# Another written-out order of the steps on TensorE, ScalarE, VectorE and GpSimd, in a fused adaLN block

## The chip, the cores and the metric

The kernel runs on one core of a Trainium2 chip. The metric is the device time of one execution in microseconds (us). Before the change it was 386.11 us, the median of three runs (385.97 to 387.96).

## The reference, cut to what matters

Two batches of 512 tokens with 256 channels go through a gated recurrent attention block with an MLP, and then through a mixture of experts. All is float32.

```
mod = silu(c) @ wmod                      # 6 rows of 256 per batch: sa, ca, ga, sb, cb, gb
h = layernorm(x) * (1 + ca) + sa
h1 = layernorm(h) * ln1w + ln1b           # inside the block
xc = silu(causal depthwise conv(h1, 4 taps) + cb)
q, k = l2norm(h1 @ Wq), l2norm(h1 @ Wk); v = layernorm(h1 @ Wv) per head of 16
u = sigmoid(xc @ Wig + big) * k * v; gamma = sigmoid(xc @ Wg + bg)
mem[t] = gamma[t] * mem[t-1] + u[t]       # scan over the tokens
out = groupnorm(layernorm(mem) * q) * gnw + gnb, times sigmoid(xc @ Wog + bog)
h = h + out @ Wo;  h2 = layernorm(h)
x = x + ga * (h + (silu(h2 @ Wgate) * (h2 @ Wval)) @ Wout)     # hidden size 1024
h3 = layernorm(x) * (1 + cb) + sb
w = top 4 of softmax(h3 @ gate.T) over 16 experts
x = x + gb * (sum_e w_e * glu_e(h3) + glu_shared(h3))          # expert size 176, shared 352
```

## The kernel before

Channels lie on the 128 partitions (two halves, c = 0 and 1) and the 512 tokens of one batch along the free dimension; for the layernorms over channels, tokens lie on the partitions instead, and TensorE transposes between the two. Every weight and every moving operand is split in a high part and a low part (`_hi`, `_lo`, both fp32r), and a product is three passes: hi x hi, lo weight x hi, hi weight x lo.

The program is written out for each engine as a list of named steps, one string per engine (lines 79 to 118), read by `plan` (line 121). A name such as `up.0.3` is a step, a batch and an index. Each engine runs its own string from left to right, in order, and nothing reorders it at run time. A step begins with waits on semaphores (`wait_ge`), and everything behind it in the string waits too. Only the strings set the order of the work; the semaphores make every order right that does not deadlock.

What the names mean, by engine:

- TensorE: `warm`, `ones`, `scale`, `shift`, `gate`, `chan` make the modulation from `c` and `wmod` (lines 1173 to 1230); `shift.1` waits for the first `wmod` chunk, `gate` and `chan.0/1` for the second, `chan.2` for the third. `t1`, `t2`, `t3` are transposes to channels (line 1161), `tw`, `tm` back to tokens (line 1168). `q, k, v, ig, ga, og, wo` are products with the small weights (`small`, lines 1133 to 1155). They wait for `wsm_ready`, a count of low parts that GpSimd has made, in the order q, k, ig, v, ga, og, o. `ssk, ssv, u, mem, oc, vo` are products with a block matrix that take means per head. `up.b.f` is one of 8 chunks of the MLP's first product (lines 1337 to 1361), 12 matmuls: its gate half waits for `silu_done`, its value half for `prod_done`, both of the chunk before. `down.b.f` (lines 1328 to 1335) is 6 matmuls. `eup`, `edown` (lines 1388 to 1429) are the same for a tile of 128 expert channels.
- ScalarE: `wsm.m` makes the high part of a small weight (line 483) from a chunk that a DMA brings, `rstd` is a rsqrt (line 497), as are `rk, rv, rm, ro`; `h1hi, h1, h2hi, h2, h3` evict transposes with scale and bias; `silu, hid, esilu, ehid` serve the MLP and the experts; `ehigh.q` makes the high part of the expert weights of tile q (line 678). A table of functions is loaded again (line 459) each time that rsqrt and silu steps alternate.
- VectorE: `var0, scaled0, shifted, var1, hn1` are the two first layernorms, `conv` the convolution, `xlo, h1lo, h2lo, h3lo, hidlo, elo` low parts, `mem` the scan, `o1, sqe, gated` the norms behind it, `prod` and `egated` the gating, `sum3, gated3, plus_x, var3, hn3` the chain between the MLP and the experts (lines 980 to 1002), `lgsub, topk` the routing, `modg`, `gbc` tiny steps on the modulation (lines 831 to 840 and 876), `scaled` a halving of the parameters.
- GpSimd: `wsm.m` low part of a small weight (line 378), `vcentre` takes the mean per head out of the weight of v (it waits for VectorE's `vsum`), `chunkhi`, `chunk` high and low part of an MLP weight chunk, `sqq, sqk, sqv` squares, `rstd` a rsqrt, `elow.q` the low part of the expert weights (line 428).

The DMAs are issued by SyncE from a list of its own (lines 282 to 353) that is not part of the change; some of its waits are on counts (`chunk_split`, `moe_ready`) that the other engines raise. Behind the last step of each string stand fixed loops for the rest of the experts (line 1451 on TensorE), which the change leaves as they are.

Of the kernel before, what the change touches and what calls it, by code (L numbers as in the profile page):

```python
# [88 lines left out]
SCALAR_PLAN = """
    rstd.0.0.0 rstd.0.0.1 shift.1 gate.0 rstd.0.1.0 rstd.0.1.1 wsm.0 wsm.1 gate.1 h1hi.0.0 h1hi.0.1 h1.0.0 h1.0.1 wsm.2  # L90
    wsm.3 wsm.4 q.0 wsm.5 xconv.0 sqk.0 sqv.0 ig.0 rk.0 rv.0 ga.0 wsm.6 h1hi.1.0 h1hi.1.1 h1.1.0 h1.1.1 sqm.0 og.0 rm.0
    q.1 sqo.0 k.1 ro.0 v.1 gated.0 xconv.1 wo.0 ig.1 ga.1 rk.1 h2hi.0.0 h2hi.0.1 h2.0.0 h2.0.1 rv.1 silu.0.0 og.1
    silu.0.1 sqm.1 hid.0.0 rm.1 hid.0.1 silu.0.2 hid.0.2 sqo.1 silu.0.3 ro.1 silu.0.4 gated.1 hid.0.3 ehigh.0.0 wo.1
    silu.0.5 hid.0.4 silu.0.6 hid.0.5 silu.0.7 hid.0.6 h2hi.1.0 h2.1.0 hid.0.7 h2hi.1.1 h2.1.1 acc.0 silu.1.0 hid.1.0
    ehigh.0.1 silu.1.1 hid.1.1 ehigh.0.2 silu.1.2 hid.1.2 silu.1.3 silu.1.4 hid.1.3 hid.1.4 h3.0 silu.1.5 ehigh.0.3
    hid.1.5 exp.0 silu.1.6 esilu.0.0 esilu.0.1 ehid.0.0 silu.1.7 esilu.0.2 hid.1.6 hid.1.7 ehid.0.1 ehigh.0.4 acc.1
    ehid.0.2 esilu.0.3 ehid.0.3 esilu.0.4 ehigh.0.5 ehid.0.4 ehigh.0.6 ehigh.0.7 esilu.0.5 h3.1 esilu.0.6 ehid.0.5
    ehigh.0.8 ehid.0.6 exp.1 esilu.0.7 ehid.0.7 ehigh.0.9
"""

VECTOR_PLAN = """
    var0.0.0 var0.0.1 scaled0.0.0 scaled0.0.1 shifted.0.0 shifted.0.1 var1.0.0 var1.0.1 hn1.0.0 scaled hn1.0.1 var0.1.2
    modc vsum h1lo.0.0 h1lo.0.1 conv.0.0 conv.0.1 xlo.0.0 scaled0.1.2 xlo.0.1 shifted.1.2 var1.1.2 a1.0 hn1.1.2 uk.0
    uv.0 gamma.0 mem.0 h1lo.1.0 h1lo.1.1 conv.1.0 o1.0 osig.0 sqe.0 conv.1.1 gated.0 outlo.0 xlo.1.0 xlo.1.1 wo.0
    var2.0 a1.1 hn2.0 uk.1 h2lo.0 uv.1 prod.0.0 gamma.1 mem.1 prod.0.1 osig.1 hidlo.0.0 o1.1 hidlo.0.1 prod.0.2 sqe.1
    hidlo.0.2 prod.0.3 gated.1 outlo.1 hidlo.0.3 prod.0.4 wo.1 hidlo.0.4 prod.0.5 var2.1 hidlo.0.5 prod.0.6 hn2.1
    modg.0 hidlo.0.6 prod.0.7 hidlo.0.7 h2lo.1 prod.1.0 prod.1.1 hidlo.1.0 sum3.0 gated3.0 hidlo.1.1 prod.1.2 plus_x.0
    hidlo.1.2 var3.0 modg.1 prod.1.3 hn3.0 prod.1.4 hidlo.1.3 hidlo.1.4 prod.1.5 hidlo.1.5 lgsub.0 topk.0 prod.1.6 wt.0
    h3lo.0 egated.0.0 egated.0.1 prod.1.7 elo.0.0 hidlo.1.6 hidlo.1.7 egated.0.2 elo.0.1 egated.0.3 sum3.1 elo.0.2
    gated3.1 elo.0.3 plus_x.1 var3.1 egated.0.4 hn3.1 elo.0.4 egated.0.5 h3lo.1 egated.0.6 elo.0.5 lgsub.1 elo.0.6  # L110
    topk.1 egated.0.7 elo.0.7 gbc wt.1
"""
# [1411 lines left out]
```

## Time and profile before

| | |
|---|---|
| median of three runs | 386.11 us |
| the profiled execution | 386.52 us |
| its span, first to last instruction | 384.7 us |
| mean granted TensorE clock | 0.996 |
| busy: TensorE, its weight loads | 369.8 us (96%), 286.4 us (74%) |
| busy: VectorE, ScalarE, GpSimd | 250.4 us (65%), 200.0 us (52%), 109.5 us (28%) |
| DMA | 34.81 MB, mean 90 GB/s |

The profile is of one execution. Matmuls are pipelined: a 128x512 matmul in fp32r is shown as some 0.39 us but the next one starts 0.23 us behind it. So a TensorE that is busy to the full still does one such matmul per 0.23 us. A pause in a row is the engine's idle time before an instruction, with what ended it. "PE" is TensorE, "PEld" its weight loads, "DVE" VectorE, "ACT" ScalarE, "POOL" GpSimd.

### The profile page before, as it was taken

The page shows a single profiled execution, that of the slowest core. Times are in us where ns is not written, and L with a number is a line of the kernel's source. Part 1 is how long each engine was busy: PE and PEld are TensorE (multiplying, and loading weights), DVE is VectorE, ACT ScalarE, POOL GpSimd, SP SyncE. Part 2 cuts the span into 40 slices and gives each one's busy share as a digit, 9 for nine tenths or more (in the row PEclk, how much of TensorE's full clock was granted, in tenths as well). Part 3 has the DMA queues.
Part 4 walks back from the last instruction along what each step waited for, and adds up shares of the span by engine and source line. Part 5 has one row for each costly group of instructions (what it writes and reads, how often), then busy time and mean ns, then how long its engine had stood idle before and what let it go on. Part 6 is the DMA issues. An engine that isn't in the chain of part 4 may idle for free.

```text
span 384.7 us, 4582 instructions
## 1 busy us (share of the span) xinstructions
PE 369.8 (96%) x1590; PEld 286.4 (74%) x1590; DVE 250.4 (65%) x443; ACT 200.0 (52%) x314; POOL 109.5 (28%) x94
## 2 busy tenths in 40 slices
...
GB/s 231 359 9 0 55 55 166 0 0 0 84 96 2 41 0 3 124 45 69 177 70 113 204 97 95 95 109 141 122 111 95 95 97 123 54 68 148 126 84 55
DMA packets 18759, 34.81 MB, mean 90 GB/s; under 512 B 2576, under 2 KB 6032, under 8 KB 18736
## 3 DMA queue, kind: packets, MB, share of 16 engines
...
q8 instruction: 13, 0.21, 0.2%
...
## 4 chain that ended last, share of the span: by engine, by line
PE 84%; ACT 5%; DVE 5%; DMA 2%; issue 1%; POOL 1%; SPq 1%; DVEq 0%; ACTq 0%
PE ps L1391 12%; PE ps L1392 12%; PE ps L1393 12%; PE ps L1428 5%; PE ps L1424 5%; PE ps L1425 5%; PE ps L1343 4%; PE ps L1348 4%; PE ps L1344 4%; PE ps L1111 3%; PE ps L1128 3%; PE ps L1112 3%; DMA w<-in_wmod 2%; PE ps L1146 2%; PE ps L1147 1%
## 5 line engine op out<-in xcount | busy, mean ns | idle before, releaser
L367 POOL TENSOR_TENSOR wsm_lo<-w,wsm_hi 128x768 fp32r<-128x768 f32 (+1 forms) x40 | 70.2, 1758 | 238.3 <-ACT wsm_hi L689 219.5
L1391 PE MATMUL ps<-b_hi,wsm_hi 128*128 128x512 f32 x200 | 79.3, 396 | 0.1
L1392 PE MATMUL ps<-b_hi,wsm_lo 128*128 128x512 f32 x200 | 78.9, 395 | 0.0
L1393 PE MATMUL ps<-b_lo,wsm_hi 128*128 128x512 f32 x200 | 78.9, 394 | 0.0
L701 ACT ACTIVATE a_hi<-w 128x512 fp32r<-128x512 f32 x50 | 31.6, 631 | 86.5 <-DVE w L1055 83.6
L1051 DVE TENSOR_TENSOR w<-w,gate_b 128x512 f32<-128x512 f32 x44 | 41.7, 948 | 39.6 <-ACT w L695 39.6
L1060 DVE TENSOR_TENSOR a_lo<-w,a_hi 128x512 fp32r<-128x512 f32 x50 | 38.8, 777 | 30.0 <-ACT a_hi L701 30.0
L695 ACT ACTIVATE w<-ps 128x512 f32<-128x512 f32 x50 | 29.9, 597 | 38.9 <-PE ps L1393 38.6
L1391 PEld LDWEIGHTS ps<-b_hi,wsm_hi 128*128 128x128 f32 x200 | 37.7, 188 | 9.2 <-issue 0.6
L1393 PEld LDWEIGHTS ps<-b_lo,wsm_hi 128*128 128x128 f32 x200 | 37.7, 188 | 8.8
L1392 PEld LDWEIGHTS ps<-b_hi,wsm_lo 128*128 128x128 f32 x200 | 37.7, 188 | 8.7
L1055 DVE TENSOR_TENSOR w<-w,ps 128x512 f32<-128x512 f32 x50 | 34.4, 687 | 14.3 <-PE ps L1393 10.8
L1424 PE MATMUL ps<-a_hi,wsm_hi 128*128 128x512 f32 x96 | 38.1, 397 | 0.0
L1425 PE MATMUL ps<-a_hi,wsm_lo 128*128 128x512 f32 x96 | 37.9, 395 | 0.0
L1428 PE MATMUL ps<-a_lo,wsm_hi 128*128 128x512 f32 x96 | 30.2, 395 | 0.2 <-DVE a_lo L1060 0.2
L689 ACT ACTIVATE wsm_hi<-w 128x768 fp32r<-128x768 f32 x33 | 27.5, 834 | 3.6 <-PE ps L1128 3.2
L1343 PE MATMUL ps<-b_hi,wff_hi 128*128 128x512 f32 x64 | 27.2, 424 | 0.0
L1344 PE MATMUL ps<-b_hi,wff_lo 128*128 128x512 f32 x64 | 25.2, 393 | 0.0
L459 ACT ACT_TABLE_LOAD x17 | 21.8, 1283 | 1.0 <-PEq L1518 0.7
L1428 PEld LDWEIGHTS ps<-a_lo,wsm_hi 128*128 128x128 f32 x96 | 18.0, 188 | 4.8 <-DVE a_lo L1060 0.7
L1425 PEld LDWEIGHTS ps<-a_hi,wsm_lo 128*128 128x128 f32 x96 | 18.1, 189 | 4.1
L1424 PEld LDWEIGHTS ps<-a_hi,wsm_hi 128*128 128x128 f32 x96 | 18.1, 188 | 4.1
...
## 6 DMA issues: line engine op xcount, KB each, us to landing
w<-in_wmoe SPq DMA_DIRECT2D x33, 384.0 KB, 3.2
...
```

What stands on the lines that cost most here:

```text
L367: return nc.gpsimd.tensor_tensor(lo, raw, f32(hi), ALU.subtract)
L1051: nc.vector.tensor_tensor(first[:, j, :], W[b][1][:, j, :], gate_b[b][:, n % GATES, :], ALU.mult).then_inc(s(f"mprod{b}"), 1)
L1055: nc.vector.tensor_tensor(W[b][3][:, j, :], first[:, j, :], up_bank, ALU.mult).then_inc(s(f"mgated{b}"), 1)
L1060: nc.vector.tensor_tensor(a_lo[b][:, j, :], W[b][3][:, j, :], f32(a_hi[b][:, j, :]), ALU.subtract).then_inc(s(f"mlo{b}"), 1)
L1343: mm(out, wff_hi[:, k, o:o + P], b_hi[b][:, k, :], start=k == 0, stop=False)
L1344: mm(out, wff_lo[:, k, o:o + P], b_hi[b][:, k, :], start=False, stop=False)
L1391: mm(bank, mgu(wsm_hi, slot, k, which), b_hi[b][:, k, :], start=k == 0, stop=False)
L1392: mm(bank, mgu(wsm_lo, slot, k, which), b_hi[b][:, k, :], start=False, stop=False)
L1393: last = mm(bank, mgu(wsm_hi, slot, k, which), b_lo[b][:, k, :], start=False, stop=k == KC - 1)
L1424: mm(PS[2 * b][:, m, :], mdn(wsm_hi, slot, m), a_hi[b][:, j, :], start=i == 0, stop=False)
L1425: mm(PS[2 * b][:, m, :], mdn(wsm_lo, slot, m), a_hi[b][:, j, :], start=False, stop=False)
L1428: last = mm(PS[2 * b][:, m, :], mdn(wsm_hi, slot, m), a_lo[b][:, j, :], start=False, stop=False)
```

## The change

The four strings are replaced by four others with the same steps in another order. Nothing else differs. The new order was made with two assumptions on what steps cost: tiny VectorE steps are blocked by GpSimd, and transposes are half work. Below are the new strings' parts that differ from the old ones (minus lines before, plus lines after).

```diff
 TENSOR_PLAN
-    warm.2 ones scale shift.0 shift.1 gate.0 gate.1 chan.0 chan.1 t1.0.0 t1.0.1 chan.2 q.0 qlo.0 k.0 klo.0 v.0 ig.0
+    ones warm.2 scale shift.0 gate.0 gate.1 chan.0 chan.1 shift.1 t1.0.0 t1.0.1 chan.2 q.0 k.0 qlo.0 klo.0 v.0 ig.0
     iglo.0 ssk.0 ssv.0 ga.0 t1.1.2 u.0 og.0 mem.0 q.1 qlo.1 oc.0 k.1 klo.1 vo.0 v.1 wo.0 ig.1 tw.0 iglo.1 ga.1 ssk.1
-    t2.0 ssv.1 og.1 up.0.0 u.1 up.0.1 mem.1 up.0.2 down.0.0 oc.1 up.0.3 vo.1 up.0.4 down.0.1 down.0.2 wo.1 up.0.5 tw.1
-    down.0.3 up.0.6 down.0.4 up.0.7 t2.1 down.0.5 down.0.6 down.0.7 up.1.0 up.1.1 tm.0 up.1.2 down.1.0 down.1.1 up.1.3
-    down.1.2 up.1.4 t3.0 down.1.3 up.1.5 logits.0 down.1.4 up.1.6 wt.0 up.1.7 eup.0.0 eup.0.1 eup.0.2 edown.0.0
-    down.1.5 down.1.6 down.1.7 eup.0.3 tm.1 edown.0.1 eup.0.4 edown.0.2 edown.0.3 eup.0.5 t3.1 edown.0.4 eup.0.6
-    logits.1 eup.0.7 edown.0.5 edown.0.6 wt.1
+    t2.0 og.1 ssv.1 up.0.0 u.1 up.0.1 up.0.2 mem.1 up.0.3 oc.1 down.0.0 vo.1 up.0.4 down.0.1 wo.1 down.0.2 tw.1
+    down.0.3 up.0.5 down.0.4 up.0.6 t2.1 up.0.7 down.0.5 up.1.0 down.0.6 down.0.7 down.1.0 tm.0 up.1.1 up.1.2 down.1.1
+    up.1.3 t3.0 up.1.4 down.1.2 logits.0 down.1.3 up.1.5 up.1.6 wt.0 up.1.7 down.1.4 down.1.5 down.1.6 eup.0.0 down.1.7
+    eup.0.1 tm.1 eup.0.2 edown.0.0 eup.0.3 edown.0.1 eup.0.4 edown.0.2 edown.0.3 eup.0.5 t3.1 eup.0.6 edown.0.4
+    logits.1 eup.0.7 edown.0.5 wt.1 edown.0.6
 SCALAR_PLAN (first part)
-    rstd.0.0.0 rstd.0.0.1 shift.1 gate.0 rstd.0.1.0 rstd.0.1.1 wsm.0 wsm.1 gate.1 h1hi.0.0 h1hi.0.1 h1.0.0 h1.0.1 wsm.2
-    wsm.3 wsm.4 q.0 wsm.5 xconv.0 sqk.0 sqv.0 ig.0 rk.0 rv.0 ga.0 wsm.6 h1hi.1.0 h1hi.1.1 h1.1.0 h1.1.1 sqm.0 og.0 rm.0
+    rstd.0.0.0 rstd.0.0.1 gate.0 wsm.0 rstd.0.1.0 wsm.1 rstd.0.1.1 shift.1 h1hi.0.0 h1hi.0.1 h1.0.0 h1.0.1 wsm.2 wsm.3
+    gate.1 wsm.4 q.0 xconv.0 sqk.0 sqv.0 ig.0 rk.0 rv.0 ga.0 wsm.5 h1hi.1.0 h1hi.1.1 h1.1.0 h1.1.1 sqm.0 og.0 rm.0 q.1
...
+    silu.0.1 hid.0.0 sqm.1 hid.0.1 silu.0.2 rm.1 silu.0.3 sqo.1 ro.1 hid.0.2 gated.1 silu.0.4 wo.1 hid.0.3 hid.0.4
+    ehigh.0.0 ehigh.0.1 silu.0.5 hid.0.5 silu.0.6 hid.0.6 h2hi.1.0 silu.0.7 h2.1.0 h2hi.1.1 h2.1.1 silu.1.0 hid.0.7
+    hid.1.0 acc.0 ehigh.0.2 silu.1.1 hid.1.1 silu.1.2 silu.1.3 hid.1.2 h3.0 silu.1.4 hid.1.3 exp.0 hid.1.4 silu.1.5
...
 VECTOR_PLAN
-    var0.0.0 var0.0.1 scaled0.0.0 scaled0.0.1 shifted.0.0 shifted.0.1 var1.0.0 var1.0.1 hn1.0.0 scaled hn1.0.1 var0.1.2
-    modc vsum h1lo.0.0 h1lo.0.1 conv.0.0 conv.0.1 xlo.0.0 scaled0.1.2 xlo.0.1 shifted.1.2 var1.1.2 a1.0 hn1.1.2 uk.0
-    uv.0 gamma.0 mem.0 h1lo.1.0 h1lo.1.1 conv.1.0 o1.0 osig.0 sqe.0 conv.1.1 gated.0 outlo.0 xlo.1.0 xlo.1.1 wo.0
+    var0.0.0 var0.0.1 scaled0.0.1 scaled0.0.0 shifted.0.0 scaled shifted.0.1 var1.0.0 var1.0.1 hn1.0.0 hn1.0.1 vsum
+    var0.1.2 modc h1lo.0.0 h1lo.0.1 conv.0.0 conv.0.1 xlo.0.0 xlo.0.1 scaled0.1.2 shifted.1.2 var1.1.2 a1.0 uk.0
+    hn1.1.2 uv.0 gamma.0 mem.0 conv.1.0 h1lo.1.0 h1lo.1.1 osig.0 o1.0 sqe.0 conv.1.1 gated.0 outlo.0 xlo.1.0 xlo.1.1
+    wo.0 var2.0 a1.1 hn2.0 gamma.1 uk.1 h2lo.0 uv.1 prod.0.0 mem.1 hidlo.0.0 prod.0.1 modg.1 prod.0.2 modg.0 o1.1
+    hidlo.0.1 osig.1 sqe.1 gbc prod.0.3 gated.1 hidlo.0.2 outlo.1 hidlo.0.3 prod.0.4 wo.1 hidlo.0.4 var2.1 prod.0.5
+    hn2.1 hidlo.0.5 prod.0.6 hidlo.0.6 prod.0.7 h2lo.1 hidlo.0.7 prod.1.0 hidlo.1.0 sum3.0 gated3.0 prod.1.1 plus_x.0
+    hidlo.1.1 var3.0 prod.1.2 hn3.0 prod.1.3 hidlo.1.2 hidlo.1.3 lgsub.0 prod.1.4 topk.0 hidlo.1.4 prod.1.5 hidlo.1.5
...
 POOL_PLAN
-    wsm.0 wsm.1 vcentre rstd.1.0 wsm.2 wsm.3 wsm.4 chunkhi.0 rstd.1.1 wsm.5 wsm.6 chunk.0 chunkhi.1 sqq.0 chunk.1
-    chunkhi.2 chunkhi.3 chunk.2 sqq.1 chunk.3 sqv.1 chunkhi.4 chunk.4 sqk.1 chunkhi.5 rstd.0.2 elow.0 chunk.5 rstd.1.2
-    elow.1 elow.2 rstd.0.3 elow.3 elow.4 elow.5 rstd.1.3 elow.6 elow.7
+    wsm.0 vcentre wsm.1 rstd.1.0 chunkhi.0 wsm.2 wsm.3 chunkhi.1 chunk.0 rstd.1.1 wsm.4 wsm.5 chunk.1 chunkhi.2 sqq.0
+    chunk.2 chunkhi.3 sqq.1 wsm.6 chunk.3 chunkhi.4 sqk.1 sqv.1 chunkhi.5 chunk.4 chunk.5 rstd.0.2 elow.0 elow.1
+    rstd.1.2 elow.2 rstd.0.3 elow.3 elow.4 elow.5 rstd.1.3 elow.6 elow.7
```

## Rows read from the trace of the kernel before

**Rows 1.** The page's head.
```profile
span 384.7 us, 4582 instructions
```

**Rows 2.** Sums by stretch: length, busy of five units, granted clock, DMA share, GB/s.
```profile
0.00:16.40 16.40, 13.88 (x58) 9.11 (x58) 10.23 (x36) 8.06 (x19) 3.11 (x22) 1.00 0.87 292
16.40:78.80 62.40, 56.55 (x212) 38.43 (x213) 50.93 (x96) 53.09 (x82) 38.27 (x33) 0.97 0.18 58
78.80:182.30 103.50, 103.50 (x461) 80.98 (x460) 69.42 (x137) 56.24 (x88) 16.76 (x12) 1.00 0.14 43
182.30:205.00 22.70, 20.72 (x102) 16.35 (x101) 20.58 (x46) 13.35 (x19) 8.85 (x6) 1.00 0.33 105
205.00:384.70 179.70, 175.17 (x760) 141.48 (x759) 99.25 (x132) 69.23 (x108) 42.48 (x23) 1.00 0.36 109
```

**Rows 3.** Waits of TensorE: sum in us, times, longest.
```profile
PE ps L1161 <- DVE w L759: 2.8, 2, 1.6
...
PE ps L1290 <- ACT w L468: 1.6, 2, 1.3
PE ps L1307 <- DVE w L921: 1.4, 2, 1.0
PE ps L1111 <- ACT a_hi L624: 1.3, 1, 1.3
```

**Rows 4.** The line that loads small weights, its first issue alone.
```profile
L286 SPq DMA_DIRECT2D w<-in_wsm x1: 613/613/613, 5.2 to 5.2; - x1
...
DMA to landing us min/median/max: 8.1/8.1/8.1
```

**Rows 5.** Timeline of the start: start, duration, engine, line, operation, count, pause.
```profile
8.51 1.88 PE L1199 MATMUL ps<-w,cB 128*128 128x512 f32 x4
...
12.43 0.30 ACT L467 ACTIVATE rr<-mv,const 128x2 f32<-128x2 f32 x1 [0.27 <-DVE mv L754]
...
13.78 1.14 ACT L488 ACTIVATE wsm_hi<-w 128x512 fp32r<-128x512 f32 x2
...
13.93 0.73 DVE L759 TENSOR_SCALAR w<-hm,mv,rr 128x256 f32<-128x256 f32 x2
...
16.46 0.76 PE L1146 MATMUL ps<-a_hi,wsm_hi 128*128 128x512 f32 x1 [0.24 <-ACT a_hi L505]
...
20.20 3.81 POOL L367 TENSOR_TENSOR wsm_lo<-w,wsm_hi 128x512 fp32r<-128x512 f32 x3
...
23.67 0.40 PE L1111 MATMUL ps<-a_hi,wsm_hi 128*128 128x512 f32 x1
```

**Rows 6.** Sums by stretch, two short ones around q.0.
```profile
16.50:19.80 3.30, 3.30 (x8) 2.65 (x9) 3.19 (x12) 3.21 (x6) 2.54 (x5) 0.50 0.74 270
20.00:23.30 3.30, 3.30 (x16) 2.69 (x15) 3.19 (x5) 2.76 (x5) 3.30 (x4) 1.00 0.02 6
```

**Rows 7.** Timeline: tm.1 on TensorE and hn3.1 on VectorE.
```profile
174.50 1.03 PE L1168 MATMUL ps<-mats_sb,w 128*128 128x128 f32 x8
...
183.94 2.92 DVE L759 TENSOR_SCALAR w<-hm,mv,rr 128x256 f32<-128x256 f32 x4 [0.52 <-POOL rr L425]
```

**Rows 8.** Groups of instructions on VectorE: busy us, mean ns of one.
```profile
L971 DVE TENSOR_TENSOR w<-w,ps 128x512 f32<-128x512 f32 x16 | 10.9, 682 | 9.1 <-PE ps L1348 8.9
...
L983 DVE TENSOR_TENSOR hm<-hm,ps 128x1024 f32<-128x1024 f32 x2 | 2.4, 1216 | 0.1
L994 DVE TENSOR_TENSOR hm<-hm,w 128x1024 f32<-128x1024 f32 x2 | 2.4, 1214 | 0.0
```

**Rows 9.** The line of the experts' low part: ns at least, median, at most.
```profile
L1060 DVE TENSOR_TENSOR a_lo<-w,a_hi x50: 680/693/2320, 164.8 to 377.5; 128x512 fp32r<-128x512 f32 x50
```

**Rows 10.** Timeline: hn2.1 and t2.1, hn3.0 and t3.0.
```profile
116.90 1.38 DVE L759 TENSOR_SCALAR w<-hm,mv,rr 128x256 f32<-128x256 f32 x4 [0.65 <-POOL rr L425]
...
119.09 1.04 PE L1161 MATMUL ps<-mats_sb,w 128*128 128x128 f32 x8
...
141.63 1.38 DVE L759 TENSOR_SCALAR w<-hm,mv,rr 128x256 f32<-128x256 f32 x4
...
143.27 0.93 PE L1161 MATMUL ps<-mats_sb,w 128*128 128x128 f32 x7
```

More of the change, by code:

```diff
@@ L92 @@
[L92 to L96, printed above, removed]
@@ L97 @@
-    ehid.0.2 esilu.0.3 ehid.0.3 esilu.0.4 ehigh.0.5 ehid.0.4 ehigh.0.6 ehigh.0.7 esilu.0.5 h3.1 esilu.0.6 ehid.0.5
-    ehigh.0.8 ehid.0.6 exp.1 esilu.0.7 ehid.0.7 ehigh.0.9
+    rstd.0.0.0 rstd.0.0.1 gate.0 wsm.0 rstd.0.1.0 wsm.1 rstd.0.1.1 shift.1 h1hi.0.0 h1hi.0.1 h1.0.0 h1.0.1 wsm.2 wsm.3
+    gate.1 wsm.4 q.0 xconv.0 sqk.0 sqv.0 ig.0 rk.0 rv.0 ga.0 wsm.5 h1hi.1.0 h1hi.1.1 h1.1.0 h1.1.1 sqm.0 og.0 rm.0 q.1
+    sqo.0 wsm.6 k.1 ro.0 v.1 gated.0 xconv.1 wo.0 ig.1 ga.1 rk.1 h2hi.0.0 h2hi.0.1 h2.0.0 h2.0.1 rv.1 og.1 silu.0.0
```

13 lines of the change are left out of this document (6 added, 7 removed).

## The prediction

> **What bounds the kernel now.** I read the sums by stretch first [rows 1, 2]. The reader is to see that TensorE is the bound almost everywhere. From 78.8 to 182.3 us it is busy for all of 103.5 us, and from 205 us to the end for 175.2 of 179.7, the rest being the tail. Order can therefore change only three things: the start, the single-batch attention (16.4 to 78.8 us, 5.9 us of pauses), and the stretch 182.3 to 205 us (2.0 us of pauses). Next the waits of TensorE [rows 3]: rsqrt chains of ScalarE, the o1 step of VectorE, the gated output, and 2.8 us before two transposes (t2.0 about 1.2, t3.1 1.6). In the attention stretch VectorE and ScalarE are busy for 51 and 53 of 62.4 us, so a delay there moves everything behind it. Behind 78.8 us TensorE has no slack to give back: each pause that a new order makes is added to the end.
>
> The code of the steps does not change, so no instruction is added or removed (the few words on VectorE's tiny steps and the transposes name assumptions behind the order, and nothing that runs); the steps that the plans list end at about 205 us, and the fixed loops behind them stay. The sum is made against the profiled execution: 386.52 us, of which 384.7 is the span; the median of the three runs is 0.41 us lower.
>
> **The start (SCALAR_PLAN, VECTOR_PLAN, TENSOR_PLAN).** ScalarE's `wsm.0` now stands ahead of `rstd.0.1.0`, and `wsm.1` ahead of `rstd.0.1.1`. `wsm.0` reads a weight chunk issued at 5.2 us that lands 8.1 us later, at 13.3 [rows 4]. Before, `rstd.0.1.0` ran at 12.43 and `wsm.0` at 13.78 without waiting [rows 5]. Now `rstd.0.1.0` is queued behind a wait that ends at 13.3: wsm.0 to 13.9, rstd to 14.4, wsm.1 to 15.0, `rstd.0.1.1` to 15.5. The second hn1 of VectorE (0.73 us) ends at 16.2 and `t1.0.1` starts at 16.3 in place of 14.8. TensorE's `shift.1` (1.88 us [rows 5]) goes from the pause before the second wmod chunk to behind `chan.1`: it runs from 14.1 to 15.9 and fits under that wait, so it costs nothing more; without the wait it would cost 1.7 us by itself. The first matmul of q.0 goes from 16.46 to about 17.9 us: +1.5.
>
> Against this stands the clock. From 16.5 to 19.8 us the granted clock was 0.50, which is the 1.2 GHz level; before it TensorE had done two-column products and short transposes; from 20 us it is 1.00 [rows 6]. q.0 ran 8 matmuls 0.427 us apart in place of 0.233. With shift.1's full products just before, I take q.0 at full clock: 8 x 0.194 = 1.6 us won. That part is bounded from both sides: 0 if the clock is low anyway, 1.6 if not.
>
> What is late next is GpSimd. Its order is now wsm.0, vcentre, wsm.1, rstd.1.0, chunkhi.0, wsm.2, wsm.3. vcentre waits for vsum, which VectorE does behind the late hn1 (16.2 to 17.1); then 1.2, 1.3, 1.35, 1.04, 1.3 and 1.3 us give 24.6 for the fourth low part, which v.0 waits for. Before, v.0 began at 23.67, and the three low parts ended at 24.0 [rows 5]. So TensorE, though full clock saved it 1.6 us, begins v.0 0.9 us later. VectorE begins its two convolutions (3.16 us each) 1.5 us later, and scaled0.1.2 now stands behind xlo.0.1, where 0.6 us of waiting is no longer filled: var1.1.2 ends at 33.8 for 31.4. `hn1.1.2` goes behind `uk.0`, away from the chain that reached it, and wins 0.9 us back, since its run was stretched to 2.3 us. `wsm.4` on GpSimd and `wsm.5` on ScalarE come later too; og.0 then waits until about 42.3. Carried on with the same durations, VectorE ends conv.0.1 at 26.7, xlo.0.1 28.7, scaled0 30.3, shifted 32.0, var1 33.8, a1 35.0, uk 36.3, hn1 37.7, uv 40.4 (39.1 before), gamma 41.1, mem 43.4 (42.7 before). ScalarE's sqm.0 is 0.8 late, og's tanh 1.1, and the o1 pair 1.0 to 1.5 by the one engine or the other. I take +1.4 us at oc.0, near the upper, because each wait that is entered anew costs some 0.1 us; the bounds are 0 and +3.0 (both delays in full, low clock).
>
> From oc.0 to t2.0 the chain is the same one with the same neighbours: 0, bounds -0.5 and +0.5. That GpSimd does chunk.4 and chunk.5 ahead of rstd.0.2 costs nothing: 2 x 2.4 us end near 69.3, and var2.0 ends behind 69.6 + 1.4. In exchange chunk.5 leaves the place behind elow.0.
>
> **The MLP of both batches.** TensorE is saturated, so I looked at each new neighbour pair. A product step is 0.68 us on VectorE [rows 8] and a copy or silu 0.6 on ScalarE; one `up` is 12 matmuls, 2.8 us, one `down` 1.4.
> og.1 now runs before ssv.1, so the rsqrt chain of v gets its input 2.8 us later and u.1 waits 0.3 us. up.0.2 directly behind up.0.1, with hidlo.0.0 ahead of prod.0.1: 0.2. oc.1 at 12.0 us behind u.1 with o1.1 ready at 13.0: 0.2.
> t2.1: hn2.1 ended at 118.3 and t2.1 began at 119.1 [rows 10]. In the new order t2.1 stands 2.8 us earlier on TensorE, one `up` less before it, while var2.1 stands behind hidlo.0.4 and its rstd on GpSimd behind two elow (1.85 us each): +0.5.
> up.1.0 stands right behind down.0.5, with h2lo.1 still being made: +0.35.
> t3.0: hn3.0 ended at 143.0, t3.0 began at 143.3 [rows 10]; from tm.0 on TensorE did 12.6 us of other work. Now it is three ups and a down, 9.8 us. What has to be done in that time is sum3 1.22, gated3 1.22, plus_x 1.21 [rows 8], var3 1.8, rstd 1.35, hn3 1.4, with prod.1.1 and hidlo.1.1 between and handing over: 10.4 us. modg.1 (1.5 us) has gone from there. +0.65.
> Sum of these: 2.2 us. The bounds are 0 (all fit) and +5.
>
> **The experts' start.** t3.1 had a pause of 1.62 us, and edown.0.4 one of 0.22 behind it. From tm.1 to the end of hn3.1 the chain took 175.5 to 186.9, and hn3.1 took 2.92 us in it [rows 7]. Between tm.1 and t3.1 TensorE now has four eups and four edowns (16.8 us) in place of 9.8. The chain fits even when stretched: -1.84 us, bounds -1.9 and -1.0. wt.1 stands one edown earlier, 4.2 us behind logits.1, with lgsub 0.7, exp 0.3, elo.0.5 and topk 2.3: +0.2. gbc (2.4 us here) leaves the place before wt.1 and takes some 0.7 in a quieter one; that wait for the second batch's first tile was not on TensorE's account, so 0.
>
> **Sum.** +1.4 + 2.2 - 1.84 + 0.2 = +2.0: 386.52 + 2.0 = 388.5 for the profiled execution, and with 0.41 off, 388.1 us.
>
> **VectorE and GpSimd together.** The row of L1060 is 680 ns at the least, 693 in the middle and 2320 at the most for the same shape [rows 9]; the long ones lie over GpSimd's low parts, and steps that read PSUM are not stretched. The Trainium skill, page "SBUF — State Buffer", section "Who interferes with whom", says that a VectorE instruction with two SBUF inputs fully blocks against a GpSimd instruction that reads SBUF, and does not merely slow down. By that rule, the trace agrees at 2320 ns, and a new order with two elow back to back (elow.0, elow.1) is a longer lock than any before batch 1's rstd. What it would do here is the third rival, priced from rows.
>
> **Rivals.**
> (1) It ends on the other side: the start costs nothing. This decides at the first weight chunk: if the ScalarE wait for it is short, q.0 is not late and the full clock counts in full, up to 0.9 us at v.0. With hand-offs that hold, -1.84 of t3.1 and about -0.3 remain: 384.0 us. For it: the 1.2 GHz stretch is real. Against: the landing at 13.3 is in the rows, and behind v.0 VectorE and ScalarE set the pace. Chance 0.14.
> (2) The hand-offs of the MLP all fit, the start is late as I say: +1.4 - 1.84 + 0.2 = -0.2: 385.9 us. For it: in the old order 103.5 us ran without any pause, through margins of 0.3 us. Chance 0.17.
> (3) The lock falls on a hand-off. One stretched hn or gated3 adds up to 2.32 - 0.68 = 1.6 us, and elow.1 and elow.2 lie near t2.1 and t3.0: +2 to +3 on top, 390.4 us. Against: ScalarE starts elow's input late, and TensorE's work behind may not reach so far. Chance 0.12.
> (4) The clock falls in the new pause. With shift.1 gone TensorE has nothing from 8.5 to 10.6 us. If the clock is at the lower level behind it, 8 gate records cost 0.2 us more each, shift.1 twice its time, and t1.0.1 comes after 18 us: +2, 390.1 us. Against: pauses of 1.35 us elsewhere left it at 1.00. Chance 0.12.
> (0) The forecast, chance 0.45; its own range is 387.0 to 389.3.
>
> **How the numbers follow.** A change of under 0.5% (1.9 us) is about what a measurement of this kernel cannot tell from none; the marks are 384.2 and 388.0. The forecast lies on the upper one: of its 0.45 I put 0.24 above and 0.21 within. Rivals 3 and 4 are above, 2 within, 1 below. Slower 0.48, same 0.38, faster 0.14. The range 385.2 to 390.8 takes in rival 2 and most of 3 and 4, and leaves out rival 1.
>
> **What would show it.** Right: rstd of part 1 starts behind 13.9 us on ScalarE; t1's second half near 16.3; granted clock 1.00 in q.0; v.0 near 24.6; oc.0 1 to 1.5 us later; no wait at t3.1; waits under 1 us at t2.1 and t3.0. Wrong: a TensorE that is busy without a pause from 80 to 205 us (then rival 2), or oc.0 at its old place (then rival 1). I would be wrong in the mechanism if TensorE waits anywhere behind 205 us, where the order is the same.

## The result, and the profile after

| | before | changed |
|---|---|---|
| median (12 executions each, side by side) | 386.56 us | 388.52 us |
| lowest, highest | 385.96, 388.21 | 386.94, 393.14 |
| ratio to before, 95% interval | | 1.0052 [1.0031, 1.0072] |
| the profiled execution, its span | 386.52, 384.7 | 387.74, 385.9 |
| its mean granted clock | 0.996 | 1.000 |

The change makes the kernel slower by half a per cent. The execution of 393.14 us, 1.6% above the fastest of its kernel, is left out of the ratio as a slow one. The forecast of 388.1 us was 0.4 us off, inside its range; the profiled execution took 1.22 us more than the one before, where 2.0 more were forecast. The sum came out near for reasons that are partly not those of the prediction, and most of what follows is about that.

First the sums by stretch of the changed kernel, columns as in [rows 2]. They are cut where the steps at the cuts of [rows 2] now stand: q.0, the first `up`, the last `eup` ahead of t3.1, and the second batch's first expert tile. This last one already belongs to the fixed loops: TensorE's listed steps ended near 200.5 us before, and not at about 205 as the prediction has it.

```profile
0.00:17.40 17.40, 14.09 (x58) 9.03 (x58) 10.68 (x36) 7.80 (x18) 3.31 (x23) 1.00 0.89 300
17.40:81.00 63.60, 55.55 (x213) 37.07 (x214) 52.33 (x97) 52.96 (x82) 40.92 (x33) 1.00 0.16 50
81.00:185.30 104.30, 103.63 (x461) 80.93 (x460) 68.76 (x141) 57.94 (x90) 15.48 (x12) 1.00 0.14 45
185.30:205.70 20.40, 20.37 (x102) 16.66 (x101) 15.26 (x40) 13.57 (x20) 8.46 (x5) 1.00 0.33 108
205.70:385.90 180.20, 175.66 (x760) 140.95 (x758) 98.76 (x131) 69.12 (x108) 42.61 (x23) 1.00 0.36 108
```

The reader is to see what each stretch added. The start is 1.0 us longer. The attention stretch grew from 62.4 to 63.6 us although TensorE is busy for 1.0 us less (55.55 for 56.55, with q.0 now at full clock): its pauses grew by 2.2 us. The MLP stretch is 0.8 us longer and has 0.67 us of pauses where it had none. The stretch around t3.1 shrank from 22.7 to 20.4 us, with TensorE busy almost without a pause (0.03 us for 1.98). The last stretch, where the order is the same, is 0.5 us longer, and not by waiting: its pauses are 4.54 us for 4.53. TensorE took longer for the same 760 matmuls. The same two `edown` steps, early and late in the fixed loops, first before and then after:

```profile
208.59 0.62 PE L1428 MATMUL ps<-a_lo,wsm_hi 128*128 128x512 f32 x2
...
376.78 0.63 PE L1428 MATMUL ps<-a_lo,wsm_hi 128*128 128x512 f32 x2
```

```profile
209.20 0.63 PE L1428 MATMUL ps<-a_lo,wsm_hi 128*128 128x512 f32 x2
...
377.98 0.62 PE L1428 MATMUL ps<-a_lo,wsm_hi 128*128 128x512 f32 x2
```

At the first of them the changed kernel is 0.6 us late, at the last 1.2: one `eup` and one `edown` together take 4.20 us for 4.18, at a granted clock of 1.00 in both. So half of the 1.22 us of the profiled execution arose behind everything that was reordered. The profiles of all kernels below with the changed late part have the 4.20 too, and so has one with the old late part (osig.0 alone moved ahead); the others have 4.18. What sets this pace is not shown.

The waits of TensorE put names on the pauses (us in total, times, longest), against [rows 3]:

```profile
PE ps L1307 <- DVE w L921: 2.6, 2, 2.2
...
PE ps L1290 <- ACT w L468: 1.6, 2, 1.4
PE ps L1111 <- ACT a_hi L624: 1.3, 1, 1.3
PE ps L1161 <- DVE w L759: 1.2, 1, 1.2
...
PE ps L1295 <- DVE w L902: 0.5, 1, 0.5
```

L1161, the transposes, fell from 2.8 to 1.2 us: the 1.6 us before t3.1 are gone. So is a wait of 0.2 us at L1428 (edown.0.4), which is no longer in the list. L1307, the products of oc.0 behind the o1 step, rose from 1.4 to 2.6 us. L1295, 0.5 us at u.1, is new. So one wait went, and another one grew at a place to which the prediction gave nothing. The timeline around oc.0 shows why:

```profile
47.10 2.40 POOL L367 TENSOR_TENSOR wff_lo<-stage,wff_hi 128x1024 fp32r<-128x1024 f32 x1
...
47.54 2.52 DVE L927 TENSOR_SCALAR w<-w 128x1024 f32<-128x1024 f32 x1
...
47.69 0.63 ACT L468 ACTIVATE w<-w 128x512 f32<-128x512 f32 x1
...
49.98 0.75 DVE L918 SCALAR_TENSOR_TENSOR ps<-ps,par_sb,w 128x512 f32<-128x512 f32 x1
...
51.66 1.10 PE L1307 MATMUL ps<-w,mats_sb 128*128 128x512 f32 x2 [2.21 <-DVE w L921]
```

L927 is `osig.0`, the plus one and halving of the output gate. The new order has it ahead of `o1.0`; the old one had it behind. By itself it takes 0.68 us. Here it started 0.44 us after GpSimd's `chunk.2` and ended 0.56 us behind its end (49.50): it got on only once GpSimd was through. This is what the rest of the text calls the lock. The first `o1.0` (L918) could have started when ScalarE's rsqrt ended at 48.32, and started at 49.98. oc.0 stood 2.2 us in its wait for 1.0 before. In the profile of before a GpSimd step of the same kind (`chunk.1` there) ran at the same place, and VectorE sat idle under it, waiting for that rsqrt; osig.0 came later, in 0.68 us:

```profile
46.73 2.40 POOL L367 TENSOR_TENSOR wff_lo<-stage,wff_hi 128x1024 fp32r<-128x1024 f32 x1
...
47.58 0.76 DVE L918 SCALAR_TENSOR_TENSOR ps<-ps,par_sb,w 128x512 f32<-128x512 f32 x1 [0.68 <-ACT w L468]
```

The pause before t3.1 went as the prediction had it. In the profile after, hn3.1 takes 1.39 us for 2.92 [rows 7], is nearly through when GpSimd's next low part begins, and t3.1 starts without a wait:

```profile
185.44 1.39 DVE L759 TENSOR_SCALAR w<-hm,mv,rr 128x256 f32<-128x256 f32 x4 [0.21 <-POOL rr L425]
186.71 4.67 POOL L367 TENSOR_TENSOR wsm_lo<-w,wsm_hi 128x768 fp32r<-128x768 f32 x2 [1.30 <-ACT wsm_hi L689]
...
188.10 1.04 PE L1161 MATMUL ps<-mats_sb,w 128*128 128x128 f32 x8
```

Last the start of the changed kernel, against [rows 5]:

```profile
12.46 0.63 ACT L488 ACTIVATE wsm_hi<-w 128x512 fp32r<-128x512 f32 x1 [1.28 <-DMA w<-in_wsm]
...
13.42 0.30 ACT L467 ACTIVATE rr<-mv,const 128x2 f32<-128x2 f32 x1 [0.33 <-DVE mv L754]
...
17.46 0.47 PE L1146 MATMUL ps<-a_hi,wsm_hi 128*128 128x512 f32 x1 [0.24 <-ACT a_hi L505]
...
23.92 0.47 PE L1111 MATMUL ps<-a_hi,wsm_hi 128*128 128x512 f32 x1 [0.64 <-issue]
```

`wsm.0` does wait for its chunk, but in this execution the chunk landed at 12.4 us and not at 13.3. The rsqrt behind it waited for VectorE, not for ScalarE's turn. VectorE was itself late: the first tokens landed 0.45 us later than in the profile of before (first L751 at 7.75 for 7.30), `scaled` now stands between the two `shifted`, and `scaled0.0.1` ahead of `scaled0.0.0`; what each of these cost was not taken apart. q.0 came 1.0 us late but ran at full clock, and v.0 came 0.25 us late.

### The profile page after: what moved, and what is told of

Read it like the earlier page. It is cut to its first block, busy times and chain, and to the rows that moved or that the text cites. A ratio compares the mean times of both kernels' runs of the same rounds, so it can differ in the third digit from the quotient of the medians.

```text
span 385.9 us, 4581 instructions
## 1 busy us (share of the span) xinstructions
PE 369.3 (96%) x1590; PEld 284.6 (74%) x1590; DVE 245.8 (64%) x443; ACT 201.4 (52%) x314; POOL 110.8 (29%) x94
## 4 chain that ended last, share of the span: by engine, by line
PE 83%; DVE 8%; ACT 4%; DMA 1%; issue 1%; POOL 1%; SPq 1%; DVEq 0%; ACTq 0%
PE ps L1391 12%; PE ps L1392 12%; PE ps L1393 12%; PE ps L1424 6%; PE ps L1428 6%; PE ps L1425 6%; PE ps L1111 3%; PE ps L1348 3%; PE ps L1343 3%; PE ps L1344 3%; PE ps L1128 3%; PE ps L1112 3%; DVE w L852 2%; PE ps L1161 2%; DMA w<-in_wmod 1%
## 5 line engine op out<-in xcount | busy, mean ns | idle before, releaser
L367 POOL TENSOR_TENSOR wsm_lo<-w,wsm_hi 128x768 fp32r<-128x768 f32 (+1 forms) x40 | 71.2, 1782 | 241.7 <-ACT wsm_hi L689 223.3
L1051 DVE TENSOR_TENSOR w<-w,gate_b 128x512 f32<-128x512 f32 x44 | 43.7, 994 | 43.3 <-ACT w L695 43.2
L1060 DVE TENSOR_TENSOR a_lo<-w,a_hi 128x512 fp32r<-128x512 f32 x50 | 35.3, 707 | 30.0 <-ACT a_hi L701 30.0
L1428 PE MATMUL ps<-a_lo,wsm_hi 128*128 128x512 f32 x96 | 30.2, 395 | 0.0
L1428 PEld LDWEIGHTS ps<-a_lo,wsm_hi 128*128 128x128 f32 x96 | 18.0, 188 | 4.4
L977 DVE TENSOR_TENSOR a_lo<-w,a_hi 128x512 fp32r<-128x512 f32 x16 | 11.5, 720 | 15.1 <-ACT a_hi L652 15.1
```

The costliest lines, as they stand in the source:

```text
L367: return nc.gpsimd.tensor_tensor(lo, raw, f32(hi), ALU.subtract)
L1051: nc.vector.tensor_tensor(first[:, j, :], W[b][1][:, j, :], gate_b[b][:, n % GATES, :], ALU.mult).then_inc(s(f"mprod{b}"), 1)
L1060: nc.vector.tensor_tensor(a_lo[b][:, j, :], W[b][3][:, j, :], f32(a_hi[b][:, j, :]), ALU.subtract).then_inc(s(f"mlo{b}"), 1)
L1428: last = mm(PS[2 * b][:, m, :], mdn(wsm_hi, slot, m), a_lo[b][:, j, :], start=False, stop=False)
```

## The experiments

All ratios are to the kernel before, run on the same chip in the same session, with the 95% interval. A ratio is not the plain quotient of the two medians and can differ from it by up to 0.2%. The medians of before in the three sessions were 387.10 (first four kernels), 387.72 (next four) and 386.50 us (last three). The first question was where the loss sits: in the part up to t2.0, or behind it.

### The early part of the change alone

```diff
 # the changed strings up to t2.0 (TensorE), rv.1 (ScalarE), hn2.0 (VectorE), elow.0 (GpSimd);
 # behind that the strings of before
-    ... t2.0 og.1 ssv.1 up.0.0 u.1 up.0.1 up.0.2 mem.1 ...
+    ... t2.0 ssv.1 og.1 up.0.0 u.1 up.0.1 mem.1 up.0.2 ...
```

> The changed order up to t2.0, hn2.0, rk.1 and rstd.0.2, and the old order behind them. Theory (the early part alone makes the kernel slower, by the start and by a lock at osig.0): oc.0 about 2.4 us later than before, t2.0 too, t3.1's wait of 1.6 us is back, 388.5 to 389.2 us, the slowest of the four. Rival (the close hand-offs of the MLP cost what was lost): about 386.9 us.

Measured: median 389.52 us, ratio 1.0049 [1.0029, 1.0068]. As the first theory had it, the early part alone makes a loss as large as the whole change (1.0052 [1.0031, 1.0072]). The median is 0.3 us above the range that the theory gave, oc.0 came 1.9 us late and not 2.4, and this kernel was not the slowest of the four. L1307 waits 2.2 us once, L1161 is back at 2.8. That the two intervals cover each other also means that this pair shows no gain by the late part. And there is something that the changed kernel's own profile doesn't have; the sums of two short stretches:

```profile
45.00:51.80 6.80, 4.59 (x17) 2.75 (x15) 6.70 (x9) 4.95 (x8) 6.80 (x6) 1.00 0.47 145
51.80:55.20 3.40, 3.36 (x6) 1.47 (x5) 1.37 (x2) 1.09 (x3) 0.67 (x1) 0.50 0.05 19
```

Right behind the 2.2 us pause at oc.0 the granted clock is 0.50, the 1.2 GHz level, for 3.4 us. So the pause can cost more than its length.

### The late part alone

```diff
 # the strings of before up to t2.0 (TensorE), rv.1 (ScalarE), hn2.0 (VectorE), rstd.0.2 (GpSimd); behind that the changed ones.
 # GpSimd at the seam:
-    ... chunkhi.5 rstd.0.2 elow.0 chunk.5 rstd.1.2 elow.1 ...
+    ... chunkhi.5 rstd.0.2 chunk.5 elow.0 elow.1 rstd.1.2 ...
```

> The old order up to t2.0, hn2.0, rk.1 and rstd.0.2, and the changed order behind them. Theory (the late part of the change is a gain, the wait at t3.1 gone against about 0.7 us of new small waits): 1.0 to 1.3 us faster than before, 385.4 us, faster than both. Rival (the hand-offs cost 2.2 us as I had worked out): 387.0 us.

Measured: 390.29 us, 1.0063 [1.0039, 1.0087], against every theory. The seam made a case of its own. `chunk.5` now came right behind `rstd.0.2`, so on VectorE hn2.0 met it:

```profile
73.24 2.34 POOL L367 TENSOR_TENSOR wout_lo<-stage,wout_hi 128x1024 fp32r<-128x1024 f32 x1
73.30 3.40 DVE L759 TENSOR_SCALAR w<-hm,mv,rr 128x256 f32<-128x256 f32 x4 [0.93 <-POOL rr L425]
...
76.75 1.54 PE L1161 MATMUL ps<-mats_sb,w 128*128 128x128 f32 x6 [3.24 <-DVE w L759]
```

```profile
76.00:82.80 6.80, 6.05 (x19) 5.09 (x20) 3.87 (x8) 3.36 (x5) 0.00 (x0) 0.50 0.00 0
```

hn2.0 took 3.40 us for 1.38, t2.0 stood 3.2 us, and from 76.0 us, still in that wait, to 82.8 us the clock was at 1.2 GHz. This says nothing on the late part of the change, and that question is taken up again below. It looks like the lock of osig.0 at another place: VectorE's step again starts right behind a long GpSimd step and is stretched.

### The changed kernel with osig.0 back behind o1.0

```diff
-    ... h1lo.1.0 h1lo.1.1 osig.0 o1.0 sqe.0 conv.1.1 ...
+    ... h1lo.1.0 h1lo.1.1 o1.0 osig.0 sqe.0 conv.1.1 ...
```

> The changed kernel with osig.0 moved back behind o1.0 on VectorE. Theory (osig.0, 2.52 us in place of 0.68, stands in the way of o1.0 while GpSimd does chunk.2): o1.0 starts 1.4 to 1.6 us sooner, 387.0 us or 1.5 us below the changed kernel. Rival (the chain before it, rm.0, is what is late): osig.0's lock moves elsewhere and the time stays at 388.3.

Measured: 386.39 us, 0.9985 [0.9959, 1.0011], against 1.0052 [1.0031, 1.0072] of the changed kernel: the intervals lie apart. One swap of two neighbours on VectorE takes back the loss. Eleven of the twelve executions lie between 385.46 and 387.01 us. The twelfth, which is the profiled one, took 391.19:

```profile
10.53 2.51 PE L1217 MATMUL ps<-w,cB 128*128 128x256 f32 x8 [1.91 <-DMA w<-in_wmod]
```

```profile
11.90:22.10 10.20, 10.20 (x36) 7.77 (x35) 6.83 (x24) 3.28 (x10) 5.93 (x7) 0.50 0.75 265
```

Its second `wmod` chunk landed late, TensorE had nothing for 1.9 us where `shift.1` used to be, and the clock was at 1.2 GHz for the next 10.2 us. That is rival 4 of the prediction, in one execution of twelve.

### The changed kernel with the start of before

```diff
-    ones warm.2 scale shift.0 gate.0 gate.1 chan.0 chan.1 shift.1 t1.0.0 ...
+    warm.2 ones scale shift.0 shift.1 gate.0 gate.1 chan.0 chan.1 t1.0.0 ...
-    rstd.0.0.0 rstd.0.0.1 gate.0 wsm.0 rstd.0.1.0 wsm.1 rstd.0.1.1 shift.1 ...
+    rstd.0.0.0 rstd.0.0.1 shift.1 gate.0 rstd.0.1.0 rstd.0.1.1 wsm.0 wsm.1 gate.1 ...
 # likewise VectorE up to `conv.0.0` and GpSimd up to `chunkhi.1`
```

> The changed kernel with the start of all four engines as before (up to chan.2, h1.0.1, modc and vsum, wsm.3). Theory (the start is late by 1.0 us at t1 and gives most of it back by the full clock of q.0): the granted clock falls for q.0 again, v.0 some 0.3 us sooner, 0.3 to 0.5 us below the changed kernel. Rival (the start costs 1.4 us as predicted): 387.0 us.

Measured: 389.45 us, 1.0045 [1.0025, 1.0064]. No gain that can be told from the changed kernel, where 0.3 to 0.5 us were expected. The theory had the granted clock fall for q.0 again, and it did not: it was 1.00 from 16.63 to 18.73 us. So v.0 was early (22.79 us), but osig.0 was locked again, and the clock fell behind the pause:

```profile
46.27 2.41 POOL L367 TENSOR_TENSOR wff_lo<-stage,wff_hi 128x1024 fp32r<-128x1024 f32 x1
...
46.72 2.51 DVE L927 TENSOR_SCALAR w<-w 128x1024 f32<-128x1024 f32 x1
...
50.83 1.10 PE L1307 MATMUL ps<-w,mats_sb 128*128 128x512 f32 x2 [2.24 <-DVE w L921]
```

```profile
52.10:55.50 3.40, 3.22 (x6) 1.94 (x7) 1.16 (x3) 1.58 (x3) 0.02 (x1) 0.50 0.00 0
```

osig.0 came 0.8 us earlier than in the changed kernel, the chunk step too, and they met as before.

### Both repairs together

```diff
 # the kernel of the last experiment, and on VectorE
-    ... h1lo.1.0 h1lo.1.1 osig.0 o1.0 sqe.0 conv.1.1 ...
+    ... h1lo.1.0 h1lo.1.1 o1.0 osig.0 sqe.0 conv.1.1 ...
```

> The changed kernel with both of the last two edits: the start of all four engines as before, and osig.0 behind o1.0. Theory (what the change loses is osig.0's lock and the pause that shift.1 left; what it gains is the wait at t3.1): 385.3 us, 0.3% faster than before, and no execution over 389. Rival (the close hand-offs of the MLP cost as much as t3.1 gives): 387.0 us, no difference from before.

Measured: 386.42 us against 387.72, 0.9955 [0.9931, 0.9978]: faster than both kernels (the changed one had 1.0052), by 0.45% where 0.3% was expected. The highest of its executions was 387.34. In the profile (385.14 us, span 383.3) o1.0 starts at 47.25 and osig.0, behind it, takes 0.77 us. L1307 waits 1.0 us in all, and from 182 to 205 us TensorE is busy to the full:

```profile
PE ps L1307 <- DVE w L921: 1.0, 2, 0.6
```

```profile
182.00:205.00 23.00, 23.00 (x114) 18.82 (x113) 16.42 (x42) 15.32 (x22) 9.87 (x6) 1.00 0.38 115
```

### The kernel before with osig.0 alone moved ahead

```diff
-    ... conv.1.0 o1.0 osig.0 sqe.0 conv.1.1 ...
+    ... conv.1.0 osig.0 o1.0 sqe.0 conv.1.1 ...
```

> The kernel before with osig.0 alone moved ahead of o1.0 on VectorE. Theory (lock): GpSimd's chunk.1 lies there in this order, from 46.7 to 49.1, osig.0 takes over 2 us, o1.0 starts at 49.1 in place of 47.6, oc.0 waits 2.2 to 2.6 us, and the kernel is 1.5 us slower. Rival (the lock is only a record, or falls on something else): osig.0 takes 0.68 us and fits in the pause before o1.0: no difference.

Measured: 391.12 us, 1.0087 [1.0054, 1.0120]. The direction is right, the size over twice the expected 1.5 us: with one step moved by one place the median is 3.4 us higher. The profile has the lock and its sequel:

```profile
48.69 2.40 POOL L367 TENSOR_TENSOR wff_lo<-stage,wff_hi 128x1024 fp32r<-128x1024 f32 x1
48.77 2.87 DVE L927 TENSOR_SCALAR w<-w 128x1024 f32<-128x1024 f32 x1
...
51.56 0.75 DVE L918 SCALAR_TENSOR_TENSOR ps<-ps,par_sb,w 128x512 f32<-128x512 f32 x1
```

```profile
53.90:57.30 3.40, 3.33 (x6) 1.50 (x5) 1.34 (x2) 1.12 (x2) 1.94 (x2) 0.50 0.17 66
```

Again VectorE's step ends 0.55 us behind GpSimd's, and again the clock is at 0.50 for 3.4 us behind the pause at oc.0. oc.0 waited 3.0 us, for 2.2 to 2.6 expected. An estimate from these rows: 2.0 us more of waiting, and up to 1.7 us for 3.4 us at half the clock. But the clock was low in the start of this execution too (16.4 to 23.2 us), where nothing was moved, and there are six executions only. So not all of the 3.4 us has to belong to the lock.

### The kernel before with shift.1 alone moved

```diff
-    ... shift.0 shift.1 gate.0 gate.1 chan.0 chan.1 t1.0.0 ...
+    ... shift.0 gate.0 gate.1 chan.0 chan.1 shift.1 t1.0.0 ...
 # and on ScalarE behind rstd.0.1.1
```

> The kernel before with shift.1 alone moved, on TensorE behind chan.1 and on ScalarE behind rstd.0.1.1. Theory (the pause before the second wmod chunk is 2 us in executions where the chunk lands at 10.5, and the granted clock then falls in some): half the executions as before or up to 0.8 us slower, and a few of 389 to 392 us; where the clock stays at 1.00, q.0 runs at the full clock, but t1 is 1.0 to 1.7 us later. Rival (the pause costs nothing, q.0 at full clock is a gain): 386.0 us, no slow ones.

Measured: 388.34 us, 1.0022 [1.0004, 1.0040]; the highest execution was 389.21. In its profile t1 stood behind shift.1 (15.58 us for 14.14 before), ScalarE made `h1hi` only behind shift.1's result and the wsm steps, and q.0 waited for it until 18.65 us. The clock was low from 19.3 to 22.7, in the middle of q.0, although shift.1's full products had run from 13.78 on. The tokens had landed 1.0 us later than in the profile of before, so not all of this is the move. The move by itself costs 0.2%. Executions of 390 to 391 us, as rival 4 would give them, were not seen in these twelve.

### The kernel before with wsm.0 and wsm.1 alone moved

```diff
-    ... gate.0 rstd.0.1.0 rstd.0.1.1 wsm.0 wsm.1 gate.1 ...
+    ... gate.0 wsm.0 rstd.0.1.0 wsm.1 rstd.0.1.1 gate.1 ...
```

> The kernel before with ScalarE's wsm.0 and wsm.1 alone moved ahead of rstd.0.1.0 and rstd.0.1.1. First theory, of the prediction (the chunk lands at 13.3): hn1.0.1 0.9 to 1.5 us later, the kernel 0.5 to 1.0 us slower. Second theory (the chunk lands between 11.9 and 13.3, and the wait is short in most executions): 0 to 0.5 us slower, no difference that can be measured.

Measured: 389.81 us, 1.0051 [1.0025, 1.0078]. This is the first step of the prediction, alone, and here the chunk landed at 13.2 us as the prediction had it:

```profile
13.25 0.63 ACT L488 ACTIVATE wsm_hi<-w 128x512 fp32r<-128x512 f32 x1 [1.16 <-DMA w<-in_wsm]
13.79 0.28 ACT L467 ACTIVATE rr<-mv,const 128x2 f32<-128x2 f32 x1
13.96 2.54 POOL L367 TENSOR_TENSOR wsm_lo<-w,wsm_hi 128x512 fp32r<-128x512 f32 x2 [12.25 <-ACT wsm_hi L488]
...
14.34 2.31 DVE L759 TENSOR_SCALAR w<-hm,mv,rr 128x256 f32<-128x256 f32 x2 [0.91 <-ACT rr L468]
...
16.79 1.94 PE L1161 MATMUL ps<-mats_sb,w 128*128 128x128 f32 x8 [2.58 <-DVE w L759]
```

The rsqrt is held to 13.79 (13.9 was the forecast), and then the lock comes on top: hn1.0.0, 0.7 us of work, takes 2.31 beside GpSimd's low parts. TensorE waits 2.6 us, from 16.2 to 23.0 us the clock is 0.50 (before: 16.5 to 19.8), and q.0 begins at 20.09 us, 3.6 us later than before where the prediction had 1.5. So the loss, 2.1 us by the medians for 0.5 to 1.0 expected, is that of the late rsqrt, the lock and the clock together; this run does not part them.

### The repaired start with the old late part

```diff
 # the kernel of both repairs up to t2.0, rv.1, hn2.0, elow.0; behind that the strings of before
-    ... t2.0 og.1 ssv.1 up.0.0 u.1 up.0.1 up.0.2 mem.1 ...
+    ... t2.0 ssv.1 og.1 up.0.0 u.1 up.0.1 mem.1 up.0.2 ...
```

> The start of before, the changed order of the attention with osig.0 behind o1.0, and behind t2.0, hn2.0, rk.1 and rstd.0.2 the old order (chunk.5 stays ahead of rstd.0.2). Theory (the late part of the change is worth 1.3 us, the closed wait at t3.1 less small new waits): the wait at t3.1 is back, t2.0 where it was before, 1.3 us slower than the same kernel with the new late part, so the same as before to 0.1%. Rival (the late order gives nothing, as the first pair of halves seemed to say; the gain lies in the attention): 0.4% faster than before.

Measured: 387.06 us, 1.0006 [0.9983, 1.0028], against 0.9955 [0.9931, 0.9978] with the changed late part (2.0 us by the profiled executions, 1.3 expected). The wait before t3.1 is back:

```profile
184.50 2.92 DVE L759 TENSOR_SCALAR w<-hm,mv,rr 128x256 f32<-128x256 f32 x4 [0.53 <-POOL rr L425]
...
187.47 1.09 PE L1161 MATMUL ps<-mats_sb,w 128*128 128x128 f32 x8 [1.63 <-DVE w L759]
```

So the late part of the change is a gain where the early part is repaired: the kernel loses it when the part is undone. The evidence is thin. The two intervals lie just apart (0.9978 and 0.9983), and the two ran in different sessions; the next kernel, which has the changed late part but for one swap and ran in the same session, gave 385.60 us and 0.9969 [0.9949, 0.9989], 1.5 us less by the median. And with the unrepaired start no such gain was seen (1.0049 without the late part, 1.0052 with it).

### ssv.1 back ahead of og.1

```diff
 # the kernel of both repairs, and on TensorE
-    ... t2.0 og.1 ssv.1 up.0.0 u.1 ...
+    ... t2.0 ssv.1 og.1 up.0.0 u.1 ...
```

> The best kernel so far (start as before, osig.0 behind o1.0, the rest as changed) with ssv.1 back ahead of og.1 on TensorE. Theory (og.1 first makes ssv.1 late, and u.1 waits 0.5 us): that wait goes, 0.3 to 0.5 us below that kernel, 0.5 to 0.6% faster than before. Rival (uv.1 is late for another reason, ScalarE's table loads): no difference from that kernel.

Measured: 385.60 us, 0.9969 [0.9949, 0.9989], 0.3% faster than before for the 0.5 to 0.6% expected, and not to be told from 0.9955. The wait of u.1 is gone in its profile (t2.0 to u.1 8.54 us, for 8.85 with both repairs), but from t2.0 to the fifth `up` it takes 25.18 us for 25.49 and the time does not follow. The 0.3 us are too small for these measurements.

### The osig.0 repair with shift.1 back in its place

```diff
 # the changed kernel with o1.0 osig.0, and
-    ones warm.2 scale shift.0 gate.0 gate.1 chan.0 chan.1 shift.1 t1.0.0 ...
+    ones warm.2 scale shift.0 shift.1 gate.0 gate.1 chan.0 chan.1 t1.0.0 ...
 # and on ScalarE behind rstd.0.0.1
```

> The changed kernel with osig.0 behind o1.0 and with shift.1 back ahead of gate.0 on TensorE and ScalarE; wsm.0, wsm.1 and the swapped scaled0 stay. Theory (the late executions of the changed kernel come from the pause that shift.1 left): no execution over 389, median 0.1 to 0.4% under before. Rival (they come from wsm.0 ahead of rstd, whose chunk lands late, and from the lock on hn1 behind it): some of 389 to 391 us remain.

Measured: 388.20 us, 1.0027 [1.0000, 1.0054], from 385.39 to 389.67. The theory that shift.1's old place takes away the long executions fell: there are more of them, not fewer. The mean granted clock of its twelve executions is 0.986 to 0.999 with the middle near 0.990, against 0.997 to 1.000 in eleven of the twelve with shift.1 behind chan.1. Its profile:

```profile
15.90:22.80 6.90, 6.90 (x23) 5.93 (x23) 6.24 (x19) 4.62 (x8) 6.19 (x8) 0.51 0.47 167
```

Without shift.1's full products TensorE does two-column products and short transposes from 12.35 us on, with a wait of 0.85, and the clock is low from 15.9 to 22.8 us. So with wsm.0 ahead, having shift.1 behind chan.1 goes with a q.0 at full clock and its old place with a low one, in the two profiles and in the mean clocks of the twelve executions. It is not enough by itself: with shift.1 alone moved the clock fell inside q.0.

## Why the prediction was right, and where it was not

**The number.** Slower, by about what was said: 388.1 forecast, 388.52 measured. That it came so close is in part luck. For the profiled execution I forecast +2.0 us and got +1.22, and its parts were these.

| part | forecast | profile after |
|---|---|---|
| the start, seen at oc.0 | +1.4 | +0.8 |
| osig.0 under the lock | 0 (rival 3: 2 to 3) | +1.6 |
| small waits of the MLP and wt.1 | +2.4 | about +0.6 |
| the waits at t3.1 and edown.0.4 | -1.84 | -1.84 |
| from there to the second `edown` of the fixed loops | 0 | -0.5 |
| the pace of the fixed loops | 0 | +0.6 |
| sum | +2.0 | +1.2, of rounded parts |

oc.0 began 2.4 us late (51.66 for 49.27). The split is mine: o1.0 could have begun at 48.36, 0.04 us behind ScalarE's rsqrt as it did before, and began at 49.98, which is the lock, and what is left to its old 47.58 is the start. A lock of 1.6 us that the sum had at nothing was made up for by small waits that it had 1.8 us too large and a start 0.6 us too large. The median, too, rose by as much as forecast only because other executions than the profiled one took longer.

**The first weight chunk.** The step that failed is "a weight chunk ... that lands 8.1 us later, at 13.3", taken as fixed from one row [rows 4]. In the profiled executions of the other kernels it landed 6.7 to 8.0 us after its issue. In the profile after it was 7.2, and ScalarE's turn did not bind; where it landed at 13.2, with the wsm steps moved alone, the rsqrt was held until 13.79 as told, and a lock and a low clock, which were not in this step of the sum, came on top; together that cost 0.5%. So the mechanism is shown, its size depends on the landing, its own price is not known, and v.0 came at 23.92 in place of 24.6.

**q.0 at full clock.** Right: 1.00 in the profile after from 17.5 to 19.5 us, with q.0's matmuls 0.23 us apart. That shift.1 does it is supported by the last experiment. It is not the only thing: with shift.1 alone moved the clock fell inside q.0, and with the start of before, too, q.0 ran at full clock in some profiled executions (16.63 to 18.73 with the start of before in the changed kernel) and at half in others [rows 6].

**From oc.0 to t2.0: 0.** Right behind oc.0: t2.0 is late by 2.37 and oc.0 by 2.39. But the step before oc.0 was overlooked. The prediction walks VectorE as far as mem.0, and gives nothing to "osig.0 o1.0", two words of the diff that stood in the other order. It looked at the long locks of [rows 9] and put them beside the hn and gated3 steps only. Rival 3 had the mechanism and the size (1.6 us for one stretched step), at the wrong place. What would have shown it stood in the trace of before: `osig.0` reads and writes SBUF, the gap ahead of o1.0 that the new order fills with it is 0.68 us, and GpSimd's chunk step lies over that gap.

The Trainium skill, page "SBUF — State Buffer", section "Who interferes with whom", says that a tensor_scalar can enter a two-port mode, and that whichever of VectorE and GpSimd issues first then has the shared ports for its whole instruction while the other fully blocks. By that rule, the traces agree: four times, at 2.52 (twice), 2.51 and 2.87 us for 0.68, VectorE's step ended 0.55 or 0.56 us behind GpSimd's, though GpSimd had begun only 0.1 to 0.45 us before it. The prediction had quoted the section for two-input instructions alone, and so passed over a one-input step.

**The small waits.** Here the prediction added 2.2 us from hand-offs that it reckoned to be some tenths late. u.1 came as forecast (0.47 for 0.3 us), and from t2.0 to up.0.4 TensorE lost 0.6 us in all (forecast 0.7). But between 101 and 185 us, where t2.1, up.1.0 and t3.0 stand, all of TensorE's pauses come to 0.12 us for the 1.5 forecast, and wt.1 has no wait that can be seen. The chains were reckoned with handing-over times that they don't need, so rival 2 was nearer for all behind up.0.4.

**The fixed loops.** The prediction let them stay as they are and would have been wrong in its mechanism by a wait there. No new wait came, but the same work took 0.6 us longer in the profile, by the pace of 4.20 us for 4.18. This is open.

**t3.1.** Right, and shown twice: the wait is gone after, with hn3.1 clear of the low part, and back when the old late part is put in again.

**Rival 4.** Happens, but seldom: once in the twelve executions with osig.0 repaired, behind a pause of 1.9 us. In the changed kernel two executions of twelve took 392.48 and 393.14 us at a mean clock of 0.987 and 0.986; that these are the same thing was not looked at in a trace.

**What stays open.** The medians lie 1.96 us apart and the profiled executions 1.22. The clock falling behind the pause at oc.0 fits some of the rest: it did so in three of the four profiled executions with that pause (the early part alone, the start of before, osig.0 alone) and not in the changed kernel's own, which had a mean clock of 1.000. It cannot be all: two others of its twelve executions also had 1.000 and took 388.39 and 388.59 us, 0.65 and 0.85 us more than the profiled one. How often the clock falls in the changed kernel was not measured. Nor was the price of the changed start settled: the kernels with osig.0 repaired and the changed or the old start gave 0.9985 [0.9959, 1.0011] and 0.9955 [0.9931, 0.9978], which overlap.
